# An attention block: transposes alternated with projection matmuls, and normalisation of the next input moved between engines

## What was changed

On PE the eight transposes of a step are no longer followed by its chunk matmuls: the matmuls stand between the transposes. Both PV quarters of a pair stand together between the two such blocks. `prob` has four places, and an exponential waits for the transposes of two pairs before it, not of the step that last used the score tile. DVE takes both maxima of a pair before the low halves. Scaling the next x moves from DVE to GpSimd, its cast to ACT, and the statistics are taken earlier. Six of the eight output chunks are put later in the batch, and the third Q/K group two chunks later.

```diff
-        prob = sb("prob", [P, 2, T], F32)
+        prob = sb("prob", [P, 4, T], F32)
...
+        SLOTS = ([(QK, 0, (1, j)) for j in range(4)] + [(V, 0, (1, j)) for j in range(4)] +
+                 [(QK, 0, (2, j)) for j in range(4)] + [(PROJ, -1, r) for r in (0, 1)] +
+                 [(QK, 0, (3, j)) for j in range(4)] + [(PROJ, -1, r) for r in range(2, 8)] +
+                 [(QK, 1, (0, j)) for j in range(4)] + [(V, 1, (0, j)) for j in range(4)])
...
 (DVE, batch)
-                for k in range(STEPS):
-                    K, u, i = STEPS * b + k, k // 4, k % 4
-                    if not (last and k >= STEPS - 2):
-                        row_max(K + 2, k % 2)
+                for k in range(0, STEPS, 2):
+                    K, u, i, p = STEPS * b + k, k // 4, k % 4, k // 2
+                    more = not (last and k >= STEPS - 2)
+                    if more:
+                        row_max(K + 2, 0)
+                    if more:
+                        row_max(K + 3, 1)
...
                     for half in range(2):
-                        low(K, k % 2, i % 2, i // 2, half, u % 2)
+                        low(K, 0, 0, i // 2, half, u % 2)
...
+                    for half in range(2):
+                        low(K + 1, 1, 1, i // 2, half, u % 2)
...
-                        if 40 <= k < 44:
-                            if k == 40:
-                                dve.wait_ge(s_chunk, number(b, 19) + 1)
-                            norm.apply(k - 40)
...
 (GpSimd)
+            def x_apply(b, c):
+                if c == 0:
+                    pool.wait_ge(s_stat, STAT * (b + 1))
+                    hold(pool)
+                pool.tensor_scalar(xs[:, c, :], xs[:, c, :], a_x[:, c:c + 1], b_x[:, c:c + 1],
+                                   ALU.mult, ALU.add).then_inc(s_xap, 1)
...
 (ACT)
-                    act.wait_ge(s_tr, 2 * (STEPS * b + k) + 2)
+                    if not (first and k < 2):
+                        act.wait_ge(s_tr, 2 * (STEPS * b + k) - 2)
...
                     highs(k + 1)
+                    if not last and 18 <= k // 2 < 18 + CB:
+                        c = k // 2 - 18
+                        if c == 0:
+                            act.wait_ge(s_chunk, number(b, LAST_QK[3]) + 1)
+                        act.wait_ge(s_xap, CB * (b + 1) + c + 1)
+                        act.activation(xn_hi[:, c, :], xs[:, c, :], ACT.Copy).then_inc(s_xhi, 1)
...
 (PE)
-            def step_transposes(K, buf, waits):
+            def step_transposes(K, place, waits, between):
+
                 for half in range(2):
                     if waits:
                         pe.wait_ge(s_plo, 2 * K - 1 + half)
                     for j in range(4):
                         s = 4 * half + j
-                        tp = pe.transpose(tr[:, half, j, :], prob[:, buf, s * P:(s + 1) * P], ident[:])
-                    tp.then_inc(s_tr, 1)
+                        between(s)
+                        tp = pe.transpose(tr[:, half, j, :], prob[:, place, s * P:(s + 1) * P], ident[:])
+                        if j == 3:
+                            tp.then_inc(s_tr, 1)
...
+                    each = 12 if kind == V else 6
+                    steps = chunk_matmuls(kind, what, k % 2, parity(b + 1))
...
+                        for e in range(each):
+                            if 1 + e * 7 // each == s:
+                                mm = next(steps)
...
-                    step_transposes(K, 0, not (first and k == 0))
+                    block(k, not (first and k == 0))
...
-                    chunk(k)
                     values(k)
-                    step_transposes(K + 1, 1, True)
-                    chunk(k + 1)
                     values(k + 1)
+                    block(k + 1, True)
```

More of the change, by code:

```diff
@@ L54, in attention_block @@
     NCH = 32
-    STAT = 43
-    GROUP_IN, GROUP_OUT, X_HIGH = 15, 16, 37
+    STAT = 35
+    GROUP_IN, GROUP_OUT = 15, 16
+    NORM_AT = 12
     SCALE_Q = float(HD) ** -0.5
@@ L99, in attention_block @@
         nmax = small[:, 60:62]
+        a_x, b_x = xstat[:, 88:92], xstat[:, 92:96]
         scores = ctx.enter_context(nc.psum_tensor("scores", [P, 2, T], F32))
@@ L120, in attention_block @@
         s_gsum = sem("s_gsum")
+        s_xap = sem("s_xap")
+        s_xhi = sem("s_xhi")
         s_xlo = sem("s_xlo")
@@ L147, in attention_block @@
         KINDS = [("k", 0), ("k", 1), ("q", 1), ("q", 0)]
-        def slot(b, m):
[L151 to L156, removed]
+        SLOTS = ([(QK, 0, (1, j)) for j in range(4)] + [(V, 0, (1, j)) for j in range(4)] +
+                 [(QK, 0, (2, j)) for j in range(4)] + [(PROJ, -1, r) for r in (0, 1)] +
+                 [(QK, 0, (3, j)) for j in range(4)] + [(PROJ, -1, r) for r in range(2, 8)] +
+                 [(QK, 1, (0, j)) for j in range(4)] + [(V, 1, (0, j)) for j in range(4)])
+        LAST_QK = {0: 27, 1: 3, 2: 11, 3: 17}
+        assert len(SLOTS) == NCH and all(SLOTS[m][2] == (p, 3) for p, m in LAST_QK.items())
+        def slot(b, m):
+            return SLOTS[m]
         def active(b, m):
@@ L181, in pair_split @@
             if p:
-                return number(b, 8 * (p - 1) + 3) + 1
+                return number(b, LAST_QK[p]) + 1
             if isinstance(b, int) and b == 0:
                 return 4
-            return number(b - 1, 27) + 1
+            return number(b - 1, LAST_QK[0]) + 1
         def parity(b):
@@ L321, in _ @@
             gin, gout = xstat[:, 56:64], xstat[:, 64:72]
-            t1, var, t3, y, a_x, b_x = [xstat[:, 72 + 4 * i:76 + 4 * i] for i in range(6)]
+            t1, var, t3, y = [xstat[:, 72 + 4 * i:76 + 4 * i] for i in range(4)]
             class Norm:
@@ L389, in factors @@
                                                        op0=ALU.mult, op1=ALU.mult))
[L391 to L397, removed]
             def normalise_first():
@@ L408, in normalise_first @@
                 n0.factors()
+                n0.settle()
                 for c in range(CB):
-                    n0.apply(c)
+                    dve.tensor_scalar(xs[:, c, :], xs[:, c, :], a_x[:, c:c + 1], b_x[:, c:c + 1],
+                                      ALU.mult, ALU.add).then_inc(s_xap, 1)
+                    dve.wait_ge(s_xap, c + 1)
+                    dve.tensor_copy(xn_hi[:, c, :], xs[:, c, :]).then_inc(s_xhi, 1)
                 assert n0.n == STAT
@@ L474, in batch @@
                 norm = None if last else Norm(b + 1)
-                for k in range(STEPS):
-                    K, u, i = STEPS * b + k, k // 4, k % 4
-                    if not (last and k >= STEPS - 2):
-                        row_max(K + 2, k % 2)
-                    if norm and k == 36:
+                for k in range(0, STEPS, 2):
[5 more added lines that the diff above has]
+                        row_max(K + 3, 1)
+                    if norm and p == NORM_AT:
@@ L480, in batch @@
                         norm.group_out()
                     for half in range(2):
-                        low(K, k % 2, i % 2, i // 2, half, u % 2)
+                        low(K, 0, 0, i // 2, half, u % 2)
                     if i == 0 and not (first and u == 0):
                         reciprocals(UNITS * b + u - 1, (u - 1) % 2, not (first and u == 1))
-                    if i == 3 and not (first and u == 0):
-                        normalise(UNITS * b + u - 1, not (first and u == 1))
@@ L487, in batch @@
[L487 to L497, removed]
-                        if 40 <= k < 44:
-                            if k == 40:
-                                dve.wait_ge(s_chunk, number(b, 19) + 1)
-                            norm.apply(k - 40)
+                    if norm:
+                        if 2 <= p < 10:
+                            norm.stats(p - 2)
+                        if p == 10:
+                            norm.channel_means()
+                        if p == NORM_AT:
+                            norm.variance()
+                        if NORM_AT < p <= NORM_AT + 3:
+                            norm.newton()
+                        if p == NORM_AT + 3:
+                            norm.factors()
@@ L502, in batch @@
+                    for half in range(2):
+                        low(K + 1, 1, 1, i // 2, half, u % 2)
+                    if i == 2 and not (first and u == 0):
+                        normalise(UNITS * b + u - 1, not (first and u == 1))
                 if norm:
@@ L558, in batch @@
                     c = number(b, m)
-                    if kind == QK and what[1] == 3 and 0 < m // 8 < 3 and not first:
+                    if m == LAST_QK[2] and not first:
+                        load_residual(b - 1, 0)
+                        load_residual(b - 1, 1)
+                    if m == LAST_QK[0] and not first:
                         for r in range(2):
-                            if m // 8 > 1:
-                                sp.wait_ge(s_out[r], 16 * (4 * (b - 1) + 2))
```

(57 more changed lines are left out.)

## The computation

```python
xn = group_norm(x, gamma, beta)                       # 32 groups of 16 channels
qkv = jnp.einsum('oc,bchw->bohw', qkv_w, xn) + qkv_b[None, :, None, None]
q, k, v = jnp.split(qkv, 3, axis=1)
attn = jnp.einsum('bhdt,bhds->bhts', q, k) / np.sqrt(64)
attn = jax.nn.softmax(attn, axis=-1)
h_attn = jnp.einsum('bhts,bhds->bhdt', attn, v).reshape(b, c, h, w)
h_attn = jnp.einsum('oc,bchw->bohw', proj_w, h_attn) + proj_b[None, :, None, None]
return x + h_attn
```

## The kernel as it stood

| what | value |
|---|---|
| time, median of 3 runs (range) | 4444.33 us (4443.54 to 4447.14) |
| the profiled execution: time, span | 4449.15 us, 4447.4 us |
| busy share PE, DVE, ACT, POOL | 94%, 73%, 59%, 29% |
| granted TensorE clock, mean | 0.987 |
| row maximum (DVE), mean, x1024 | 1219 ns |
| exponential (ACT), mean, x1024 | 1116 ns |
| high half (ACT), mean, x2048 | 594 ns |
| low half (DVE), mean, x2048 | 686 ns |
| chunk eviction (ACT), mean, x505 | 790 ns |
| x scaled (DVE 128x1024), median, x64 | 808 ns |
| x cast to its high half (DVE 128x1024), median, x64 | 695 ns |
| start of a step's last chunk matmul to start of PV, near 125 us | 0.32 us (0.215 between chunk matmuls) |

### Its profile

The page is one execution under the profiler, slowest core; times in us unless marked ns, Lnnn a source line. Parts: engine busy times, 40 slices in busy tenths (PEclk is TensorE's granted clock), DMA queues, the critical chain, the costliest instruction groups (busy, mean ns, idle before and its releaser), DMA issues.

```text
span 4447.4 us, 95789 instructions
## 1 busy us (share of the span) xinstructions
PE 4169.4 (94%) x34920; PEld 2820.1 (63%) x34920; DVE 3242.4 (73%) x5705; ACT 2626.2 (59%) x4673; POOL 1287.7 (29%) x1483
## 2 busy tenths in 40 slices
PE   4989999999999999999999999999999999999997
PEld 3657566665666657666575666656666566665764
DVE  6777767777677777777767777676777767777774
ACT  4656566565665656556565665656656566565664
POOL 2222322323223232232322323232232322323221
PEclk9999999999999999999999999999999999999999
DMA  2000000100001010010100001000010100101001
GB/s 81 1 25 2 28 32 20 39 2 32 28 20 39 2 57 2 20 39 11 48 2 25 35 20 39 2 29 30 20 39 2 47 13 20 39 6 34 1 27 46
DMA packets 50480, 111.92 MB, mean 25 GB/s; under 512 B 6720, under 2 KB 6720, under 8 KB 49984
## 3 DMA queue, kind: packets, MB, share of 16 engines
q1 hardware_dynamic: 49984, 105.41, 6.7%
HBM read 71.84 MB, written 33.55 MB: 24 GB/s over the span
## 4 chain that ended last, share of the span: by engine, by line
PE 69%; DVE 17%; issue 9%; ACT 3%; DVEq 1%; ACTq 0%; DMA 0%; SPq 0%; POOLq 0%; POOL 0%
PE tr L854 18%; PE scores L840 16%; PE mix L824 14%; PE acc L863 12%; PE mix L812 7%; DVE small L439 5%; DVE pt_lo L445 5%; ACT pt_hi L705 2%; PE acc L871 2%; DVE rb L457 2%; DVE xstat L340 1%; ACT prob L699 1%; DVE xs L393 1%; DVE xstat L378 1%; DVE onorm L464 1%
## 5 line engine op out<-in xcount | busy, mean ns | idle before, releaser
L445 DVE SCALAR_TENSOR_TENSOR pt_lo<-tr,pt_hi 128x512 f16<-128x512 f32 x2048 | 1319.2, 686 | 1011.8 <-ACT pt_hi L705 1010.7
L699 ACT ACTIVATE prob<-scores,small 128x1024 f32<-128x1024 f32 x1024 | 1142.9, 1116 | 1061.5 <-DVE small L439 783.7
L705 ACT ACTIVATE pt_hi<-tr 128x512 f16<-128x512 f32 x2048 | 1108.6, 594 | 665.9 <-PE tr L854 665.8
L439 DVE TENSOR_REDUCE small<-scores 128x1 f32<-128x1024 f32 x1024 | 1248.1, 1219 | 104.8 <-PE scores L840 87.4
L854 PE MATMUL tr<-ident,prob 128*128 128x128 f32 x8192 | 1148.4, 283 | 79.9 <-DVE pt_lo L445 79.9
L854 PEld LDWEIGHTS tr<-ident,prob 128*128 128x128 f32 x8192 | 893.4, 143 | 387.4 <-DVE pt_lo L445 215.0
L863 PE MATMUL acc<-pt_hi,v_hi 128*64 128x256 f16 x4096 | 591.3, 285 | 1.2 <-DVE onorm L466 1.2
L840 PE MATMUL scores<-k_hi,q_hi 64*128 64x512 f32 x2048 | 463.3, 448 | 132.5 <-ACT prob L699 101.3
L863 PE MATMUL acc<-pt_lo,v_hi 128*64 128x256 f16 x4096 | 566.5, 273 | 0.0
L863 PE MATMUL acc<-pt_hi,v_lo 128*64 128x256 f16 x4096 | 566.3, 273 | 0.0
L863 PEld LDWEIGHTS acc<-pt_hi,v_hi 128*64 128x64 f16 x4096 | 228.6, 108 | 374.0 <-issue 371.1
(11 more groups left out here) (113 smaller groups left out, 4663.5 us busy)
## 6 DMA issues: line engine op xcount, KB each, us to landing
xs<-in_x SPq DMA_DIRECT2D x16, 2048.0 KB, 7.6
hs<-in_x SPq DMA_DIRECT2D x128, 256.0 KB, 2.6
out<-hs SPq DMA_DIRECT2D x128, 256.0 KB, 2.1
pt_hi<-in_L_conv_qkv_w SPq DMA_DIRECT2D x12, 256.0 KB, 2.7
pt_hi<-in_L_conv_proj_w SPq DMA_DIRECT2D x4, 256.0 KB, 2.7
pt_lo<-in_L_conv_gn_gamma SPq DMA_DIRECT2D x1, 256.0 KB, 3.8
pt_lo<-in_L_conv_gn_beta SPq DMA_DIRECT2D x1, 256.0 KB, 4.4
bias<-in_L_conv_qkv_b SPq DMA_DIRECT2D x1, 6.0 KB, 4.5
```

Of the source, the lines that this page charges most:

```text
L439: dve.tensor_reduce(nmax[:, buf:buf + 1], scores[:, buf, :], AX.X, ALU.max, negate=True).then_inc(s_max, 1)
L445: dve.scalar_tensor_tensor(out=pt_lo[at], in0=tr[:, half], scalar=P_SCALE, in1=pt_hi[at], op0=ALU.mult, op1=ALU.subtract).then_inc(s_plo, 1)
L699: act.activation(prob[:, buf, :], scores[:, buf, :], ACT.Exp, bias=nmax[:, buf:buf + 1], scale=1.0, accum_out=sums[:, ubuf, i:i + 1]).then ...
L705: act.activation(dst, tr[:, half], ACT.Copy, scale=P_SCALE).then_inc(s_phi, 1)
```

## On the chip

Change in run time: -6.0%.

| | time, us | ratio to the kernel before | 95% interval |
|---|---|---|---|
| before, median of the same call | 4445.74 | 1 | |
| after, median of 4 runs (4174.29 to 4181.86) | 4179.25 | 0.9399 | 0.9383 to 0.9416 |

The change saves 266 us, 6.0%. The profiled execution has a span of 4180.1 us and a mean granted clock of 0.996 (0.987 before).

A forecast was written before the change was run, and what follows sets the result against it. TensorE was taken as the bound, held up about 0.52 us of each 8.50 us pair; 7.88 us unstalled plus 0.13 us of stalls made 8.01, 0.49 less, 235 us over 480 steady pairs, so 4210 us (4100 to 4310).

The forecast's parts named there:

- I expect little of the alternation itself: TensorE's blocks: mixing transposes with chunk matmuls gains little, since neither border between the two kinds shows a gap.
- I count the mixed order as the same sum: TensorE's blocks: a transpose costs one slot (0.11 us) and a chunk matmul one (0.22 us), in either order.
- slow rival: TensorE's mixed order: each switch costs 0.05 us, some 20 more a pair, 1.0 us; about 4720 us; chance of slower 0.09.
- its fast one: TensorE's mixed order: transpose weights load wholly behind chunk matmuls, halving the 0.11 us slot; near 3800 us; no separate chance.
- perhaps 0.7 us four times a batch: ACT: the cast of x stands ahead of an eviction, a cost that stays after the change, 0.7 us each.
- Transposes are spread over 2.3 us, which gives both halves time: TensorE's mixed blocks: the longer spread of transposes gives VectorE's low halves and the other halves time; no separate size.
- Putting the PV quarters together drops a border of about 0.1 us a pair.: TensorE: one border fewer, about 0.1 us a pair, so the unstalled pair goes from 7.98 to about 7.88 us.
- An exponential no longer waits for the transposes of its own pair: ACT's exponentials: the next scores should find them done with some 0.7 us to spare.
- VectorE loses the scaling and cast of x: VectorE: work on the next x leaves it, 4 x 1.5 us a batch.
- Unstalled pair: TensorE: a pair that runs without a stall, forecast at about 7.88 us after one border is dropped.
- left over: TensorE: stalls that stay, from ACT's cast of x ahead of evictions and tight evictions, together some 0.13 us a pair.

## Afterwards

### Why the prediction was right, and where its steps were off

**The outcome and its main cause.** 4210 us was forecast (4100 to 4310); 4179 us was measured, 266 us less than before. The main cause is a rearrangement of three things that need one another: both row maxima first on VectorE, ahead of the low halves and so also ahead of the work on the next x; both PV quarters of a pair standing together ahead of the second step's transposes; and four places for exponentials. Put into the kernel before without the rest, the three give 4204 us, 244 of the 266 us. Alone the maxima's order gave 4471 us and the PV order 4524 us, both slower than the kernel before beside them (4447 and 4451 us). The PV order with the four places gave 4378 us, 72 us less than before, and maxima first on top of these two took it down another 175 us. The links: with maxima first alone the low halves come late, which costs about 0.18 us in every pair; with PV standing between, the second transposes start later and find them ready. PV standing between makes the second transposes late, and with two places the exponential waits for them; with four places the pair takes 7.66 and 7.87 us and not 8.03 and 8.16. The four places alone, and the maxima with only one of the other two, were not run.

Of the two things that a maximum was moved ahead of, the work on x seems to count for more. In the kernel after, where scaling and cast are off VectorE, the second maximum put back behind the low halves, but still ahead of the statistics, gave 4222 us, only 43 us more. So most of the gain can also be had with that maximum late, if little else stands ahead of it.

**What lies in the 244 us.** About 100 us is TensorE's unstalled pair, 7.97 to 7.77 us, 0.2 us over 512 pairs. The rest, some 145 us, is stalls. In the kernel before 13 pairs of a batch were 12.8 us too long together, where VectorE's work on the next x stood ahead of the second maximum; with the three parts, the same 13 pairs are 5.5 us over. These 7.3 us in each of 15 batches are 110 of the 145; the rest lies at the turns of the batches and in the first and last.

**"I expect little of the alternation itself", and "I count the mixed order as the same sum".** Right as a sum: a block takes 2.32 us in both orders, and neither the forecast's slow rival (a cost at each switch, 4720 us) nor its fast one (weight loads hidden, 3800 us) is seen. But it was counted as free, and it isn't. In the mixed order the first chunk matmul stands 0.17 us into its block and not 0.93, so it wants the bank `mix` 0.76 us sooner, and ACT's eviction is late where a cast stands ahead of it (TensorE waits 28.3 us for evictions, and 0.9 us with the casts off ACT). With the blocks put back in plain order the change takes 4130.5 us, 49 us less, and no such wait is listed. The prediction did price that wait, "perhaps 0.7 us four times a batch" (measured: 0.65), but as the price of moving the cast. The runs show it as the price of the mixed order: in plain order the four pairs with the same casts take what pairs without one take. Nor did "Transposes are spread over 2.3 us, which gives both halves time" help: in plain order TensorE has no wait for a low half that is listed, and 8.7 us of them in the mixed one.

**"Putting the PV quarters together drops a border of about 0.1 us a pair."** Mis-sized: 0.2 us. In pairs without the sums' transposes it is 0.13 us. In the others it is 0.26, since those transposes are now followed by transposes (0.27 us for the two) and not by scores (0.37), and so a second border goes.

**"An exponential no longer waits for the transposes of its own pair", and "VectorE loses the scaling and cast of x".** Most of the stalls went, as forecast, but the parts were weighed wrongly. The four places don't shorten the stalls of the x work: with them and PV together the 13 pairs were still 14.9 us over. Moving scaling and cast off VectorE gave 73 us alone, but only 29 us on top of everything else. There the work costs VectorE's pairs 3.9 us a batch, where its four pairs were 9.9 us too long before, and the casts on ACT cost 2.6 us a batch in the mixed order. The prediction added these gains; they were in good part gains on the same stalls.

**The sum.** Unstalled pair 7.88 forecast, 7.77 measured; left over 0.13 forecast, 0.22 measured (255.6 / 32 less 7.77). The two errors nearly cancel, and that the forecast came within 31 us is in part this luck. By runs: 4447 us before, 4204 with the three parts, 4131 with scaling, cast and statistics moved too (and the chunks in their new slots), 4179 with the mixed order on top. How the 73 us of the middle step split between earlier statistics, new slots and the move was not measured.

### What to carry to other kernels

Read which program order stands behind a wait: in a chain where each engine works in order, a late maximum, exponential or low half was late here because something else stood ahead of it, and moving one thing ahead made another late, so try such orders together and not one by one. Two sequences with the same slots on TensorE are not the same change if one of them wants a buffer earlier: before mixing two streams, look at who empties the second stream's bank and when. And count slots by starts; busy time by line grew by 947 us here for the same 8192 transposes.

### What the runs showed of the hardware

**VectorE and GpSimd held each other up on data in SBUF.** Three rows of the timeline of the kernel before:

```profile
1624.79 0.81 DVE L393 TENSOR_SCALAR xs<-xs,xstat 128x1024 f32<-128x1024 f32 x1
1624.96 1.77 POOL L633 TENSOR_TENSOR hs<-fl,hs 128x512 f32<-128x512 f32 x1 [2.07 <-ACT fl L692]
1625.63 1.65 DVE L396 CAST xn_hi<-xs 128x1024 f16<-128x1024 f32 x1
```

GpSimd's add, begun with 0.64 us of the scaling left, took 1.77 us (median 1.27), and the cast, begun with 1.10 us of the add left, 1.65 us (median 0.695). The row maximum, which reads PSUM, kept 1.21 us beside GpSimd's 2.13 us subtraction a little later. The Trainium skill ("SBUF — State Buffer", section "Who interferes with whom") says that the two engines share a pair of ports under an exclusive lock, that scaling and casts on VectorE can be of the kind that takes it, and that the one that comes second waits until the first is done. The trace agrees in the main: the add was 0.50 us longer than its median and the cast 0.95. That the long pairs held such collisions was not priced in the forecast.

**A stalled pair also cost clock.** The view by windows of the kernel before (window; length; PE busy; granted clock):

```profile
1616.00:1624.00 8.00, 4.21 (x32) 0.97 0.00 1
1624.00:1628.00 4.00, 4.00 (x22) 0.63 0.06 22
1628.00:1632.00 4.00, 4.00 (x35) 1.00 0.32 114
```

After 8 us in which PE was busy for 4.2, the granted clock was 0.63 on the mean of the next 4 us, that is, near the lower of its two levels (1.2 and 2.4 GHz) for most of them, though PE was busy throughout. Scores rows that otherwise start 0.23 us apart started 0.43 us apart there. So the pair behind the 12.25 us one lost time to the clock as well; how much of its own 10.37 us that was, no run separates. In the kernel after, the windows from 1502 to 1550 us, which hold the pairs with casts, all show 1.00.
